# Statistics of a group norm gathered in two lots ahead of an attention kernel's products

## What was changed

Pieces 0, 1, 2, 3, 5 and 6 are the first lot of ranged statistics and pieces 8 and 9 a second one, each with its own aggregation. Plain sums remain for pieces 4 and 7 (ScalarE) and 10 and 11 (sum on VectorE, square on ScalarE). GpSimd makes the moments of each lot out of the aggregates; TensorE adds each term as it comes, and the negative terms are gone, since VectorE takes mean squared minus the second moment and turns its sign in a second instruction. The idle products are 128 columns wide throughout, and there are 30 of them in place of 9.

```diff
-RANGED = (0, 1, 2, 3, 5)
-SCALAR_SUMMED = (4, 6)
-SUMMED = SCALAR_SUMMED + (7, 8, 9, 10, 11)
+LOTS = ((0, 1, 2, 3, 5, 6), (8, 9))
+RANGED = LOTS[0] + LOTS[1]
+SCALAR_SUMMED = (4, 7)
+SUMMED = SCALAR_SUMMED + (10, 11)
...
+            def add_sums(n):
+
+                if n >= len(SCALAR_SUMMED):
+                    pe.wait_ge(vector_summed, n + 1 - len(SCALAR_SUMMED))
+                pe.wait_ge(scalar_summed, n + 1 + min(n + 1, len(SCALAR_SUMMED)))
+                dst, wide = (group_wide, SUMS_WIDE) if n < len(SCALAR_SUMMED) else (group_ps, 2)
+                return over_groups(dst, sum_share, sums[:, n, 0:wide], start=False, stop=n == len(SUMMED) - 1)
...
             over_groups(ref_ps, member, first_mv[:, 0:1], start=True, stop=True).then_inc(ref_summed, 1)
+
+            keep_awake(8, P)
             pe.wait_ge(raw_done, STATS_AT[3])
-            keep_awake(2)
+            keep_awake(6, P)
             pe.wait_ge(raw_done, STATS_AT[4])
-            keep_awake(2)
-            pe.wait_ge(raw_done, STATS_AT[-1])
-            keep_awake(1)
+            keep_awake(3, P)
+
             pe.wait_ge(shares_ready, 3)
+            over_groups(group_wide, sum_share, idle[:, 0:SUMS_WIDE], start=True, stop=False)
+            add_sums(0)
+            keep_awake(3, P)
+            add_sums(1)
+            keep_awake(3, P)
             pe.wait_ge(moments_ready, 1)
-            over_groups(group_first, mean_share, moments[:, :], start=True, stop=False)
-            for n, i in enumerate(SUMMED):
-                if i not in SCALAR_SUMMED:
-                    pe.wait_ge(vector_summed, n + 1 - len(SCALAR_SUMMED))
-                    over_groups(group_ps[:, 0:1], off_share, sums[:, n, 0:1], start=False, stop=False)
-                    pe.wait_ge(scalar_summed, n + 1 + len(SCALAR_SUMMED))
-                    mm = over_groups(group_wide, sum_share, sums[:, n, :], start=False, stop=i == SUMMED[-1])
-                if n == len(SCALAR_SUMMED):
-                    pe.wait_ge(total_step, 2)
-                    over_groups(group_ps, sum_share, scalar_total[:, :], start=False, stop=False)
-            mm.then_inc(group_summed, 1)
-            keep_awake(1)
-            keep_awake(3, P)
+            over_groups(group_wide, lot_shares[0], moments[0][:, :], start=False, stop=False)
+            keep_awake(1, P)
+            add_sums(2)
+            pe.wait_ge(moments_ready, 2)
+            over_groups(group_ps, lot_shares[1], moments[1][:, 0:2], start=False, stop=False)
+            add_sums(3).then_inc(group_summed, 1)
+            keep_awake(6, P)
             for unit in PROLOGUE:
                 product(unit)
...
-            dve.wait_ge(sums_cleared, 2)
-            take_moments()
+                if i == LOTS[0][-1]:
+                    aggregate(mvs[0], slice(0, STATS_AT[i + 1]), aggregated)
+                if i == LOTS[1][-1]:
+                    aggregate(mvs[1], slice(STATS_AT[LOTS[1][0]], STATS_AT[i + 1]), aggregated)
+            dve.wait_ge(ref_kept, 2)
+            dve.wait_ge(sums_cleared, 1)
             for n in range(len(SCALAR_SUMMED), len(SUMMED)):
                 dve.wait_ge(x_loaded[SUMMED[n]], 16)
                 sum_distance(n)
 
             dve.wait_ge(group_summed, 1)
-            dve.tensor_scalar(var[:, :], group_ps[:, 0:1], group_ps[:, 1:2], group_ps[:, 2:3], ALU.mult, ALU.add).then_inc(var_ready, 1)
-            dve.tensor_tensor(mean[:, :], group_ps[:, 1:2], ref[:, :], ALU.add).then_inc(group_step, 1)
+            dve.tensor_scalar(minus_var[:, :], group_ps[:, 0:1], group_ps[:, 0:1], group_ps[:, 1:2],
+                              ALU.mult, ALU.subtract).then_inc(minus_var_ready, 1)
+            dve.wait_ge(minus_var_ready, 1)
+            dve.tensor_scalar(var[:, :], minus_var[:, :], -1.0, None, ALU.mult).then_inc(var_ready, 1)
+            dve.tensor_tensor(mean[:, :], group_ps[:, 0:1], ref[:, :], ALU.add).then_inc(group_step, 1)
...
+            def take_moments(i):
+
+                mv, to, before = mvs[i], moments[i], 3 * i
+                pool.wait_ge(aggregated, i + 1)
+                pool.tensor_tensor(to[:, 0:1], mv[:, 0:1], ref[:, :], ALU.subtract).then_inc(moments_step, 1)
+                if i == 0:
+                    pool.tensor_scalar(mv[:, 1:2], mv[:, 1:2], EPS / LOT_SHARES[0], None, ALU.add).then_inc(moments_step, 1)
+                pool.wait_ge(moments_step, before + (2 if i == 0 else 1))
+                pool.tensor_tensor(to[:, 1:2], to[:, 0:1], to[:, 0:1], ALU.mult).then_inc(moments_step, 1)
+                pool.wait_ge(moments_step, before + (3 if i == 0 else 2))
+                pool.tensor_tensor(to[:, 1:2], to[:, 1:2], mv[:, 1:2], ALU.add).then_inc(moments_ready, 1)
```

## The program it belongs to

```python
B, T, N, C = x.shape                    # 4, 32, 98, 384
x_n = (x - mean) / sqrt(var + 1e-5)     # group norm: 32 groups of 12 channels,
                                        # mean and var over T, N and the group's channels
qkv = x_n @ w_qkv.T                     # 12 heads of 32
attn = softmax(causal(q @ k.T * 32**-0.5))   # over T, for each of the N positions
out = x + (attn @ v) @ w_proj.T + b_proj
```

## Where the time went without the edit

| | |
|---|---|
| time, median of 3 runs | 122.88 us (122.8 to 123.27) |
| time of the profiled execution | 123.61 us |
| its span (slowest core; all cores 120.0 to 121.9) | 121.9 us |
| TensorE busy | 105.8 us (87%), 1670 matmuls |
| VectorE / ScalarE / GpSimd busy | 75.4 / 58.3 / 62.0 us |
| share of TensorE in the chain that ended last | 85% |
| share of DMA in that chain | 8% |

### One profiled run, no edit

The page is one execution under the profiler, slowest core; times in us unless marked ns, Lnnn a source line. Parts: engine busy times, 40 slices in busy tenths (PEclk is TensorE's granted clock), DMA queues, the critical chain, the costliest instruction groups (busy, mean ns, idle before and its releaser), DMA issues.

```text
span 121.9 us, 3943 instructions; the slowest of 8 cores (120.0 to 121.9 us)
## 1 busy us (share of the span) xinstructions
PE 105.8 (87%) x1670; PEld 95.3 (78%) x1670; DVE 75.4 (62%) x164; ACT 58.3 (48%) x109; POOL 62.0 (51%) x70
## 2 busy tenths in 40 slices
PE   0010599999999999999999999999999999999990
PEld 0010346889999999888898889999999999887890
DVE  1057749579119840399155946983995699787542
ACT  4036799399750973346773523871641440230200
POOL 7849981220002990089449962890695289162000
PEclk9999999999999999999999999999999999999999
DMA  2999999950002000000000000000000000500464
GB/s 64 215 268 308 322 311 330 328 211 3 5 3 48 6 0 0 5 0 0 5 5 3 0 5 5 0 5 0 5 0 5 5 0 0 202 0 5 194 250 153
DMA packets 3617, 9.98 MB, mean 82 GB/s; under 512 B 560, under 2 KB 1552, under 8 KB 3600
## 3 DMA queue, kind: packets, MB, share of 16 engines
q1 hardware_dynamic: 3600, 9.74, 25.1%
HBM read 7.18 MB, written 2.41 MB: 79 GB/s over the span
## 4 chain that ended last, share of the span: by engine, by line
PE 85%; DMA 8%; DVE 2%; SPq 1%; POOL 0%; issue 0%; ACT 0%; DVEq 0%; ACTq 0%
PE acc L388 32%; PE acc L383 17%; PE acc L385 16%; DMA x_all<-in_x 8%; PE s_bank L402 6%; PE o_bank L421 6%; PE acc L430 5%; PE o_bank L340 3%; DVE raw L633 2%; PE acc L370 1%; SPq L307 1%; POOL rstd L791 0%; ACT w_hi L540 0%; DVE x_all L606 0%; DVE var L693 0%
## 5 line engine op out<-in xcount | busy, mean ns | idle before, releaser
L739 POOL TENSOR_TENSOR probs<-probs,peak 128x384 f32<-128x384 f32 (+1 forms) x13 | 10.8, 832 | 34.4 <-DVE peak L573 34.4
L746 POOL TENSOR_TENSOR p_pair<-probs,inv_pair 128x768 f32<-128x768 f32 (+1 forms) x13 | 19.3, 1484 | 2.2 <-DVE inv_pair L582 0.9
L571 DVE TENSOR_TENSOR probs<-s_bank,mask 128x384 f32<-128x384 f32 (+1 forms) x13 | 7.2, 550 | 18.0 <-PE s_bank L402 18.0
L388 PE MATMUL acc<-x_hi,w_hi 128*128 128x386 f32 (+3 forms) x72 | 17.1, 344 | 0.3 <-ACT w_hi L540 0.3
L388 PE MATMUL acc<-x_lo,w_hi 128*128 128x386 f32 (+3 forms) x72 | 16.9, 344 | 0.0
L388 PE MATMUL acc<-x_hi,w_lo 128*128 128x386 f32 (+3 forms) x72 | 16.8, 341 | 0.0
L496 ACT ACTIVATE k_pair<-acc,k_bias,parity 128x384 f32<-128x384 f32 (+2 forms) x24 | 14.6, 673 | 2.6 <-PE acc L388 2.3
L388 PEld LDWEIGHTS acc<-x_hi,w_hi 128*128 128x128 f32 x72 | 12.7, 189 | 1.2 <-issue 0.5
L388 PEld LDWEIGHTS acc<-x_hi,w_lo 128*128 128x128 f32 x72 | 12.6, 189 | 0.8
L388 PEld LDWEIGHTS acc<-x_lo,w_hi 128*128 128x128 f32 x72 | 12.6, 189 | 0.8
L755 POOL TENSOR_TENSOR x_all<-x_all,v_bias 128x384 f32<-128x384 f32 (+1 forms) x13 | 13.2, 1017 | 0.0
(11 more groups left out here) (89 smaller groups left out, 198.9 us busy)
## 6 DMA issues: line engine op xcount, KB each, us to landing
w_raw<-in_w SPq DMA_DIRECT2D x4, 576.0 KB, 14.5
x_all<-in_x SPq DMA_DIRECT2D x2, 576.0 KB, 7.0
out<-x_all SPq DMA_DIRECT2D x2, 576.0 KB, 3.0
x_all<-in_x SPq DMA_DIRECT2D x2, 512.0 KB, 12.2
x_all<-in_x SPq DMA_DIRECT2D x1, 768.0 KB, 9.8
x_all<-in_x SPq DMA_DIRECT2D x3, 256.0 KB, 12.7
out<-x_all SPq DMA_DIRECT2D x1, 768.0 KB, 3.4
x_all<-in_x SPq DMA_DIRECT2D x1, 432.0 KB, 10.8
```

The lines of the kernel that those rows point to most:

```text
L388: mm = pe.matmul(dst, ws[wi][:, KINDS.index(kind), k, e * P:(e + 1) * P], xs[xi][:, k, last - n:last], **flags)
L739: pool.tensor_tensor(p, p, peak[0:n, t % 2, :].unsqueeze(2).to_broadcast([n, H, T]), ALU.subtract).then_inc(shifted, 1)
L746: pool.tensor_tensor(p_pair[t % 2][0:n], probs[t % 2][0:n].unsqueeze(2).to_broadcast([n, H, PAIR, T]), inv_pair[0:n, t % 2].unsqueeze(3).t ...
```

## Expected

Only the group sums hold the kernel between 16 and 24.6 us; later work, 85% on TensorE, is unchanged. Gains of 0.2 and 0.3 us less 0.2 bring rstd about 0.3 us sooner: 122.6 us, 121.8 to 123.6 (8 in 10).

## Measured

Change in run time: +0.94%.

The change makes the kernel slower: 124.07 us in the median (123.62 to 125.89, 9 runs) against 123.07 us (122.76 to 123.27, 9 runs) of the kernel before on the same chips, a ratio of 1.0094 with a 95% interval of 1.0072 to 1.0115.

What follows compares the result with a forecast made beforehand.

Steps and rivals of the forecast that it cites:

- a quicker end of the group sums: Statistics before the first product: rstd comes about 0.3 us sooner, all terms together.
- gaps of some 1.8 us at most, so I expect the products to start at full speed: TensorE, 9.3 to 24 us: narrower but more idle products, spread out, leave the products starting at full speed.
- The way to slower that the prediction named: TensorE starts the products at half speed, losing 3.2 us, about 125.8 us; slower by over 0.5% got 0.19.
- VectorE's end 0.2 us sooner: End of VectorE's statistics, before the first product: about 22.0 instead of 22.2 us, 0.2 us gained.
- The terms of the forecast: VectorE from 18.1 us: statistics of three pieces (0.65, 0.65, 0.6), two aggregations (0.51, about 0.22), two sums (0.59, 0.49).
- 0.3 us behind the last sum: TensorE behind the last sum: one product of two columns, about 0.4 us, replaces two; 0.3 us gained.
- 0.2 us for the second step of var: VectorE after the sums: two dependent steps where one of 0.29 us did, costing 0.2 us.

## Looking back

### Why the prediction was wrong

Forecast were 122.6 us, a little faster, by 0.3 us from a quicker end of the group sums. Measured were 124.07 us against 123.07, slower by 0.94%.

**The main cause.** TensorE's clock falls to its lower level while the group sums are gathered, on one or two of eight cores in each of the eight runs that count, and the slowest core sets the time. In five of these runs the slowest core is one whose mean clock fell below 0.99; in three a core at 0.993 to 1.000 is the slowest or level with it. In the profiled execution of the changed kernel core 3 was granted 0.50 from 19.5 to 25.9 us and ended at 122.7 us, core 1 ended at 122.1 us with a mean clock of 0.984, and the six others ended at 120.0 to 121.0 us. What goes before the fall: from 15.0 to 19.5 us TensorE had 2.2 us of work, with 1.20 and 1.12 us of idle time in front of the first two sums, where the kernel before ran wide idle products without a break. With the gaps filled by wider idle products and with 60 instructions fewer the same new statistics took 0.9984 of the time before (0.9964 to 1.0004), with every core at 0.996 or more; with the change's own gaps and 60 instructions fewer they took 1.0178 (1.0129 to 1.0226), though from four runs at 123.67 to 126.01 us only. The kernel before with its old statistics and the narrow idle products took 1.0378; in its profiled execution the two cores whose clock fell ended at 125.9 and 123.0 us and the six others at 120.2 to 121.8 us.

This is the clock gate that the Trainium skill describes (TensorE: Matmul & The Clock Gate, Part 1: The HAM clock gate: "the default state is throttled, and activity releases the throttle"), with two levels. The trace agrees: 1.00 and 0.50 in the stretches of core 3, and 0.83 us against 1.47 us for the same three idle products.

**The step that failed** is the one from the longest gap in TensorE's work to its speed: "gaps of some 1.8 us at most, so I expect the products to start at full speed". The gaps were even shorter, 1.56 us at most, and the clock fell all the same on some cores; on others, as on core 0 with 1.46 and 1.06 us idle, it held. So the longest gap did not tell it, and the prediction had put one gap beside another kernel's steady row of wide products without asking what the gaps together do. The way to slower that the prediction named, half speed when the products start with 3.2 us lost, had the right engine and the wrong place: the clock fell at 19.5 us on core 3, 5.7 us before the first product and among the sums, and most of the 2.0 us that core 3 lost went before the first product, 1.02 us in the sums and 0.62 us behind idle products that ran at half speed in front of it.

**VectorE's end 0.2 us sooner:** mis-sized. The median over the eight cores of the last read's start moved from 20.86 to 20.80 us. The terms of the forecast add up to 3.7 us from 18.1, which is 21.8 us and not its 22.0, and it had no wait for data: on every core VectorE now stands 0.28 to 0.55 us waiting for pieces of x between the first lot's aggregation and its last sum, where the kernel before waited for none behind its aggregation.

**0.3 us behind the last sum:** right where the clock held. From the last read to VectorE's first step after the sums it took 0.64 to 0.73 us on six cores, against 0.91 to 1.29 on the eight of the kernel before.

**0.2 us for the second step of var:** right. From the first step to the first w_hi it took 1.21 us in place of 1.03 on most cores. So from the last read to w_hi the chain gains about 0.1 us net where the clock held, and the 0.9984 with filled gaps and fewer instructions, 0.2 us with an interval that includes none, agrees with a gain as small as that.

**The instructions.** The prediction gave no price to the 64 instructions of TensorE more in front of the groups. In the forms with filled gaps they have one: 1.0043 with the change's number, 0.9984 with 60 fewer. In the first, two cores of the profiled execution loaded a 14th packet of code, ended 3.8 and 4.0 us behind their last addition in place of 2.6 us, and were the slowest two; in the second every core loaded 13 packets and ended after 2.5 to 2.6 us. On the two slow cores the 14th packet moved 0.7 us behind the start of the last addition; with nine narrow idle products more all eight cores had 14 packets, the last one 2.4 to 3.7 us ahead of that addition, and ended after 2.5 to 3.1 us. So a late packet and a long end go together; that the packet delays the last store was not shown by itself.

### What to carry to other kernels

Products that only keep TensorE's clock up are part of the schedule: when waits are moved or idle products made narrower, lay out TensorE's work and its waits over the whole stretch ahead of the dense work, and fill the waits with wider products rather than with more of them. They cost where the array is still slow: with products of 344 columns in front of the first sum one core took 5.55 us for nine idle products that took 3.34 us on another, and VectorE's first step after the sums came 1.70 us behind its last read there, against 0.73 us. Look at the granted clock of each core in that stretch, since one core in eight that falls sets the time. When instructions are added or taken out ahead of a long stream, make one variant of equal behaviour with another number of them before the cause of a small difference is told.

### What the runs showed of the hardware that was not expected

- With the number of TensorE's instructions come and go stops that wait for nothing the profile shows: none in the kernel before; with 20 fewer (wide idle products, new statistics) two or three stops of 1.6 to 3.0 us in all on each core, all in the attention products; with 100 more (1720 matmul records and as many weight loads, against 1670) one stop of 0.6 to 1.1 us. Each of these stops of 0.3 us or more ends 2.1 to 2.8 us after a packet of code has moved. The Trainium skill (Runtime: NRT & Kernel Launch, Instruction fetch mechanics) says that code comes in blocks of 16 KiB through a DMA queue of the sequencer, at a cost that is mostly hidden. The trace agrees with the blocks, 13 packets of code and 0.21 MB; the stops, as they follow packets at so even a distance, speak for a cost that is not always hidden here, though no run changed the code's place alone.
- The granted clock reads 1.00 in stretches where TensorE is still at half speed: a wide idle product took 1.28 us from 13.45 to 19.9 us on the slowest core of the kernel before, twice the 0.64 us behind the sums, at a granted clock of 1.00. With six idle products fewer between and behind the first sums, core 0 read 1.00 from 12 to 28 us, while its six idle products behind the sums took 2.91 us against 1.58. Here the column could be read after a first fall and not before it; until then the duration of equal products told the speed.
- The same gaps brought the clock down on some cores and not on others, and on other cores in the next run. What decides it for one core was not found.
